# Token attention: which units of maxima stand at the even places, and what VectorE does first in a set

## The chip, the core and the metric

One core of a Trainium2 chip runs the whole program. The metric is the device time of one execution in microseconds (us). TensorE (PE) multiplies matrices into PSUM, VectorE (DVE) and ScalarE (ACT) read PSUM and write back, GpSimd (POOL) adds in SBUF, and SyncE (SP) issues most DMAs. The engines run their own instruction streams in order and meet at semaphores.

## The reference, cut to what matters

A convolution with neighbourhood attention, then token attention, then experts. The change is in token attention, of two images with 2304 tokens and 8 heads each:

```python
q = shape(hidden_states @ wq); k = shape(hidden_states @ wk); v = shape(hidden_states @ wv)
scores = jnp.einsum('bhqd,bhkd->bhqk', q, k)
scores = scores + compute_bias(rel_bias, S, S)
attn = jax.nn.softmax(scores.astype(jnp.float32), axis=-1).astype(scores.dtype)
out = jnp.einsum('bhqk,bhkd->bhqd', attn, v)
```

The bias depends on key minus query alone, and beyond 27 positions (`REACH`) it is one constant on either side. So a tile of scores far from the diagonal needs one number, and only columns near the diagonal need a bias of their own.

## The kernel before, in words

Token attention runs 16 heads (2 images x 8), one after the other, in steps; a step works on the scores of head n and prepares head m = n+1. Tokens are 18 tiles of 128 (`KT`), and 6 bands of 3 tiles (`BANDS`, `CT`). A **slot** is a band of 384 queries against two key tiles; there are 9 slots in a band and 54 in a head. Slots go in **sets** of two, the last of a band alone (`SETS`): 5 sets in a band, 30 in a head, numbered 0 to 29 here.

For each slot TensorE writes scores to `a_s` in two lots, the high products (`a_q_hh`, line 1278) of all slots of the set and then the low products (`a_q_lm`, line 1283). The low products also carry the row's maximum. `a_s` has four PSUM banks, so two slots: before the high products of a slot TensorE waits until the exponentials of the slot two before it are done (line 1276). VectorE adds the near bias to the scores (`add_near`, line 1437), ScalarE takes the exponential into `a_p` (line 1399), and TensorE weighs the values with it (`weigh`, line 1293). ScalarE takes the slots in order. Of the 30 sets, 11 have near adds: 0; 5, 6; 11, 12; 17, 18; 22, 23; 28, 29.

A row's maximum is needed ahead of its scores. It is found from high products alone, in 54 **units** of 128 queries against six key tiles (a group; three groups): `find_max` on TensorE writes `a_m` (line 1267), VectorE adds the near bias there (line 1464), where the unit has one, and reduces `a_m` to `a_tm` (`read_max`, line 1468). `a_m` holds one unit, so TensorE waits with each unit until the one before has been read. One unit goes with each slot. The unit of a set's first slot, the **first maxima**, is found right behind the set's low products; that of its second slot, the **second maxima**, at the start of the next set's turn, behind the `weigh` of the set before. After a band's nine units VectorE joins them (`join_max`), and SP turns the result through HBM into rows of `a_q_lm`. The units of head n run 36 slots (`FIRST_MAX`) ahead, so in slots 0 to 35 they are those of the running head's bands 2 to 5, and from slot 36 on those of the next head's bands 0 and 1.

The twelve projections of the next head (`PROJ`, three matmuls each, line 1260) go to the sets that `PROJ_SET` lists, ahead of their scores; ScalarE rounds them (lines 1382, 1385) and VectorE splits off the rest (lines 1491, 1493). At the third set of each band the output of the band before is projected (line 1301) and divided (lines 1501, 1505).

TensorE's order in a set is: second maxima of the set before, output, projection, scores, first maxima, `weigh` of the set before. VectorE's is: second maxima of the set before, division, split, join, near adds to the scores, first maxima.

Of the kernel before, what the change touches and what calls it, by code (L numbers as in the profile page):

```python
# [26 lines left out]
BANDS = SIDE // BROWS  # L27
# [23 lines left out]
KT = TOK // TILE  # L51
CT = BAND // TILE
# [930 lines left out]
GROUPS = KT // (2 * CT)  # L983
# [2 lines left out]
PROJ = [(1, 0), (1, 1), (0, 0), (1, 2), (1, 3), (1, 4), (1, 5), (0, 1), (0, 2), (0, 3), (0, 4), (0, 5)]  # L986
SETS = [range(PAIRS * c + j, PAIRS * c + min(j + 2, PAIRS)) for c in range(BANDS) for j in range(0, PAIRS, 2)]
SPC = len(SETS) // BANDS
PROJ_SET = [15, 16, 18, 19, 20, 21, 23, 24, 25, 26, 28, 29]
FIRST_MAX = 4 * PAIRS  # L990
QK_SET = 4
KEEP, OUT = 0, 2
# [17 lines left out]
NEAR = [(c, kt) for c in range(BANDS) for kt in range(KT) if near_cols(kt, c)]  # L1010


def max_unit(u):

    c, rest = divmod(u, CT * GROUPS)
    group, r = divmod(rest, CT)
    return CT * c + r, group


def spot(kt):  # L1020
# [33 lines left out]
def attention_stage(env, x_hi, x_lo, tok, v_store, bias_store, max_store, w_head, w_o, w_f, loaded, expert_w):  # L1054
# [5 lines left out]
    with ExitStack() as ctx:  # L1060
# [62 lines left out]
        def weighs(n):  # L1123

            return n is not None and not (isinstance(n, int) and n == N)
# [5 lines left out]
        def chunk_before(n, c):  # L1131

            return (n, c - 1) if c else (n - 1, BANDS - 1)

        def has_before(n, c):
            return left_over(n) if c == 0 else weighs(n)

        def sets(n):

            return range(len(SETS) if not (isinstance(n, int) and n == N) else OUT + 1)  # L1140
# [4 lines left out]
        def half(n):  # L1145

            return n // 2 if isinstance(n, int) else n.number() // 2
# [9 lines left out]
        def unit_at(n, m, a, g):  # L1157

            if g < FIRST_MAX:
                return (n, a, UNITS - FIRST_MAX + g) if weighs(n) else None  # L1160
            return (m, 1 - a, g - FIRST_MAX) if m is not None else None

        def join_at(n, m, a, g):

            if g % PAIRS:
                return None
            c = (g - FIRST_MAX) // PAIRS - 1
            if c < 0:
                return (n, a, BANDS + c) if weighs(n) else None
            return (m, 1 - a, c) if m is not None else None  # L1170
# [83 lines left out]
        def _(pe):  # L1254
# [42 lines left out]
            def output(n, a, c):  # L1297

                pe.wait_ge(s["kept"], BANDS * n + c + 1)
                for k in range(CT):  # L1300
                    mm = pe.matmul(misc[:, 0, k * ZC:(k + 1) * ZC], o_f[:, tile(k)], wo_f[a][:, :], start=True, stop=True)
                mm.then_inc(s["z"], 1)

            def step(n, m, m_next, a):
# [27 lines left out]
                for i in sets(n):  # L1332
# [3 lines left out]
                    if j == OUT and has_before(n, c):  # L1336
# [4 lines left out]
                        output(pn, a if c else b, pc)  # L1341
                    if m is not None and i in PROJ_SET:
                        p = PROJ_SET.index(i)
                        if p == 0:
# [20 lines left out]
        def _(act):  # L1365
# [12 lines left out]
            def project(m, b, i):  # L1378
                which, c = PROJ[i]
                act.wait_ge(s["proj"], 2 * BANDS * m + i + 1)  # L1380
                if which:
                    act.activation(k_hl[b][:, chunk(c)], misc_cols(), ACT.Identity,
                                   bias=cst[:, C_ONE:C_ONE + 1]).then_inc(s["proj_hi"], 1)
                else:
                    act.activation(q_hh[b][:, chunk(c)], misc_cols(), ACT.Copy).then_inc(s["proj_hi"], 1)
# [18 lines left out]
            def step(n, m, m_next, a):  # L1404
# [3 lines left out]
                for i in sets(n):  # L1408
                    c, j = divmod(i, SPC)
                    if m is not None and i in PROJ_SET:  # L1410
                        project(m, b, PROJ_SET.index(i))
                    if weighs(n):
# [12 lines left out]
        def _(dve):  # L1425
# [32 lines left out]
            def read_max(m, b, u):  # L1458

                qt, group = max_unit(u)  # L1460
                dve.wait_ge(s["max"], UNITS * m + u + 1)
                for bank, first, tab, width in near_parts(u):
                    sc = m_ps[:, bank, first:first + width]
                    dve.tensor_tensor(sc, sc, bias_m[b][:, tab:tab + width], ALU.add).then_inc(s["max_near"], 1)  # L1464
                if near_parts(u):
                    dve.wait_ge(s["max_near"], NEAR_MAX[UNITS] * m + NEAR_MAX[u + 1])
                to = tile_max[:, qt, group * 2 * CT:(group + 1) * 2 * CT].rearrange("p (t two) -> p two t", two=2)
                dve.tensor_reduce(to, m_ps[:, :, 0:BAND].rearrange("p b (t x) -> p b t x", x=TILE), AX.X,  # L1468
                                  ALU.max).then_inc(s["max_read"], 1)

            def join_max(m, b, c):

                sides = bias_m[b][:, MUN:MT].rearrange("p (r y) -> p r y", y=SIDES)[:, :, 15 - CT * c:SIDES - CT * c]
                dve.wait_ge(s["max_read"], UNITS * m + CT * GROUPS * (c + 1))
                dve.tensor_tensor(sided[:, :, :], tile_max[:, CT * c:CT * (c + 1), :], sides, ALU.add).then_inc(s["sided"], 1)
                dve.wait_ge(s["sided"], BANDS * m + c + 1)
                if c >= 2 or not isinstance(m, int) or m:
                    dve.wait_ge(s["row_in"], ROWS * BANDS * m + ROWS * (c - 1))
                dve.tensor_reduce(m_neg[:, c % 2, :], sided[:, :, :], AX.X, ALU.max, negate=True).then_inc(s["max_col"], 1)

            def split_proj(m, b, i):
                which, c = PROJ[i]
                dve.wait_ge(s["proj_hi"], 2 * BANDS * m + i + 1)
                if which:
                    tiles = lambda buf: buf.rearrange("p (t x) -> p t x", x=TILE)
                    for part in range(2):

                        low = rows(1 - part)
                        mine = slice((CT * c + part) % 2, CT, 2)
                        to = tiles(k_hl[b][low, chunk(c)])[:, mine, :]  # L1490
                        ins = dve.tensor_tensor(to, tiles(misc[low, 0, 0:BAND])[:, mine, :], to.bitcast(F32), ALU.subtract)
                else:
                    ins = dve.tensor_tensor(q_lm[b][:, chunk(c)], misc_cols(), q_hh[b][:, chunk(c)].bitcast(F32),
                                            ALU.subtract)
                ins.then_inc(s["proj_lo"], 1)

            def divide(n, c):

                dve.wait_ge(s["z"], BANDS * n + c + 1)
                z = misc[:, 0, 0:CT * ZC].rearrange("p (k z) -> p k z", z=ZC)  # L1500
                dve.reciprocal(recip[:, :], z[:, :, P]).then_inc(s["recip"], 1)
                dve.wait_ge(s["recip"], BANDS * n + c + 1)
                if c or not isinstance(n, int) or n:
                    dve.wait_ge(s["added"], BANDS * n + c)
                dve.tensor_tensor(head_out[:, c % 2, :, :], z[:, :, 0:P],  # L1505
                                  recip[:, :].unsqueeze(2).to_broadcast([P, CT, P]), ALU.mult).then_inc(s["out"], 1)

            def split_qk(m):
                dve.wait_ge(s["qk_hi"], 1 * m + 1)
                dve.tensor_tensor(qk_lo[:, :], qk_f[:, :], qk_hi[:, :].bitcast(F32), ALU.subtract).then_inc(s["qk_lo"], 1)  # L1510

            def step(n, m, m_next, a):
                b = 1 - a
                if n is None:
                    split_qk(m)
                def maxima(g):
                    unit = unit_at(n, m, a, g)
                    if unit is not None:
                        of, buf, u = unit
                        if u == 0:  # L1520
                            dve.wait_ge(bm_in[buf], 16 * (half(of) + 1))
                        read_max(of, buf, u)

                for i in sets(n):
                    c, j = divmod(i, SPC)
                    for g in SETS[i - 1][1:] if i else ():
                        maxima(g)
                    if j == OUT and has_before(n, c):
                        divide(*chunk_before(n, c))
                    if m is not None and i in PROJ_SET:  # L1530
                        split_proj(m, b, PROJ_SET.index(i))
                    join = join_at(n, m, a, SETS[i][0])
                    if join is not None:
                        join_max(*join)
                    if weighs(n):
                        if i == 0:
                            dve.wait_ge(bs_in[a], 16 * (half(n) + 1))
                        for g in SETS[i]:
                            add_near(n, a, g)
                    maxima(SETS[i][0])  # L1540
                    if n is not None and m is not None and i == QK_SET:
                        split_qk(m)

            run(dve, step)


# [383 lines left out]
```

## Time and profile before

| | us |
|---|---|
| median of 3 runs | 3256.55 (3253.17 to 3260.98) |
| the profiled execution | 3255.91 |
| its span | 3254.10 |
| TensorE busy | 2854.6 (88%) |
| VectorE busy | 2019.6 (62%) |
| ScalarE busy | 1478.4 (45%) |
| GpSimd busy | 278.6 (9%) |
| reducing maxima, line 1468, 864 times | 826.5 |
| exponentials, line 1399, 912 times | 743.9 |

The profile is of one execution. Its span runs from the first to the last instruction; 1.81 us of the execution lie around it. Shares are means over stages with different limits, so a stage has to be looked at by itself; head 6 of token attention, from 1514.43 us on, is the one looked at most here. The mean granted clock of TensorE is 0.918 of 2.4 GHz.

### The profile page before, as it was taken

To read this page: it belongs to the slowest core of one execution; us is meant where nothing else is said; L and a number is where in the kernel's file an instruction comes from. 1 tells how busy PE (TensorE), PEld (TensorE's weight loads), DVE (VectorE), ACT (ScalarE), POOL (GpSimd) and SP (SyncE) were. 2 spreads that over 40 slices of the span, in tenths; PEclk is the share of its full clock that TensorE was granted. 3 is DMA by queue.
4 is the path that set the end of the run, shared out by engine and by line. 5 is a ranking of instruction groups with operands and counts; after the bars stand their busy time and mean duration, and the time that the engine had idled before them with its cause. 6 is when DMAs were issued, how large, how long until landed. Compare 5 with 4: busy or idle time off the path is not lost. (4 is left out here: it accounts for less than half of the span.)

```text
span 3254.1 us, 53073 instructions
## 1 busy us (share of the span) xinstructions
PE 2854.6 (88%) x16684; PEld 1969.0 (61%) x16684; DVE 2019.6 (62%) x3853; ACT 1478.4 (45%) x2421; POOL 278.6 (9%) x332
## 2 busy tenths in 40 slices
PE   6678949885999999999999999999999986999999
PEld 5667848763455545545545555554555466888888
DVE  4413423324677767767777766776777657777777
ACT  2333324322444444444444544444444445555555
POOL 0000000111000000000000000000000002111111
PEclk9855965686999999999999999999999977999999
DMA  2251054014000000000000000000000000000000
GB/s 77 61 81 24 30 96 59 8 49 168 11 13 3 13 11 11 5 11 13 3 11 13 11 5 11 13 3 11 13 4 8 1 1 1 6 5 5 5 5 5
DMA packets 112844, 71.69 MB, mean 22 GB/s; under 512 B 80128, under 2 KB 106560, under 8 KB 111848
## 3 DMA queue, kind: packets, MB, share of 16 engines
q1 hardware_dynamic: 110056, 59.14, 8.2%
q0 software_dynamic: 2304, 9.44, 2.2%
q8 instruction: 125, 2.05, 0.4%
q14 instruction: 71, 0.58, 0.1%
q10 hardware_dynamic: 288, 0.48, 0.0%
HBM read 47.67 MB, written 21.36 MB: 21 GB/s over the span
## 5 line engine op out<-in xcount | busy, mean ns | idle before, releaser
L1399 ACT ACTIVATE a_p<-a_s,a_bias_s 128x768 f32<-128x768 f32 (+1 forms) x912 | 743.9, 864 | 716.4 <-PE a_s L1283 475.7
L1468 DVE TENSOR_REDUCE a_tm<-a_m 128x6 f32<-128x768 f32 x864 | 826.5, 957 | 234.4 <-PE a_m L1267 220.8
L1293 PE MATMUL a_o<-a_p,a_v 128*64 128x384 f32 x3456 | 666.5, 502 | 0.3 <-ACT a_p L1399 0.3
L1267 PE MATMUL a_m<-a_k_hl,a_q_hh 64*128 64x384 f32 x1728 | 348.9, 400 | 126.0 <-DVE a_tm L1468 109.0
L1278 PE MATMUL a_s<-a_q_hh,a_k_hl 128*128 128x384 f32 x1728 | 414.2, 357 | 7.9 <-issue 6.7
L1267 PEld LDWEIGHTS a_m<-a_k_hl,a_q_hh 64*128 64x128 f32 x1728 | 164.6, 187 | 404.7 <-DVE a_tm L1468 394.6
L1293 PEld LDWEIGHTS a_o<-a_p,a_v 128*64 128x64 f32 x3456 | 205.9, 136 | 253.3 <-issue 242.1
L1278 PEld LDWEIGHTS a_s<-a_q_hh,a_k_hl 128*128 128x128 f32 x1728 | 290.6, 189 | 72.5 <-issue 58.5
L1283 PE MATMUL a_s<-a_q_lm,a_k_hl 64*128 64x384 f32 x1728 | 281.9, 395 | 0.0
L1248 POOL TENSOR_TENSOR tok<-tok,a_ho 128x384 f32<-128x384 f32 x96 | 96.5, 1005 | 1786.2 <-DVE a_ho L1505 1786.2
L1778 DVE SCALAR_TENSOR_TENSOR e_wf<-e_g_ps,e_b,e_wf 128x384 f32<-128x384 f32 x288 | 177.8, 617 | 112.8 <-ACT e_wf L1738 86.4
L1738 ACT ACTIVATE e_wf<-e_h_ps 128x384 f32<-128x384 f32 x288 | 141.8, 492 | 224.6 <-PE e_h_ps L1700 224.6
L519 PE MATMUL n_sc<-n_q,n_k 104*128 104x60 f32 (+3 forms) x768 | 152.9, 374 | 89.5 <-DMA n_k<-qk_store 86.6
L1464 DVE TENSOR_TENSOR a_m<-a_m,a_bias_m 128x128 f32<-128x128 f32 (+2 forms) x640 | 130.1, 244 | 138.5 <-PE a_m L1267 133.9
L1784 DVE TENSOR_TENSOR e_alo<-e_wf,e_ahi 128x384 fp32r<-128x384 f32 x288 | 213.2, 740 | 0.0
L519 PEld LDWEIGHTS n_sc<-n_q,n_k 104*128 104x128 f32 x768 | 152.8, 301 | 94.4 <-DMA n_k<-qk_store 88.1
L1283 PEld LDWEIGHTS a_s<-a_q_lm,a_k_hl 64*128 64x128 f32 x1728 | 133.3, 186 | 121.1 <-issue 121.1
L1437 DVE SCALAR_TENSOR_TENSOR a_s<-a_bias_s,a_s 128x155 f32<-128x155 f32 (+2 forms) x448 | 136.8, 359 | 60.9 <-PE a_s L1283 60.4
L1745 ACT ACTIVATE e_ahi<-e_wf 128x384 fp32r<-128x384 f32 x288 | 148.7, 516 | 0.4 <-DVE e_wf L1778 0.4
L1823 POOL TENSOR_TENSOR t<-t,e_wf 128x384 f32 (+1 forms) x96 | 97.8, 1019 | 449.9 <-DVE e_wf L1792 449.9
L593 ACT ACTIVATE n_p<-n_sc,hscale 128x496 f32<-128x496 f32 x96 | 64.9, 676 | 153.6 <-PE n_sc L519 153.6
L612 DVE TENSOR_TENSOR n_olo<-n_ob,n_ohi 128x384 fp32r<-128x384 f32 x24 | 13.3, 556 | 189.8 <-ACT n_ohi L582 189.7
(231 smaller groups left out, 4241.6 us busy)
## 6 DMA issues: line engine op xcount, KB each, us to landing
n_q<-qk_store POOLq DMA_DIRECT2D x48, 192.0 KB, 14.0
n_k<-qk_store SPq DMA_DIRECT2D x48, 192.0 KB, 13.1
v_store<-v_sb SPq DMA_DIRECT2D x6, 1152.0 KB, 5.1
a_v<-v_store SPq DMA_DIRECT2D x16, 432.0 KB, 4.3
e_wf<-w SPq DMA_DIRECT2D x3, 1536.0 KB, 10.0
a_q_lm<-max_store SPq DMA_DIRECT2D x192, 1.5 KB
t<-x SPq DMA_DIRECT2D x2, 1152.0 KB, 7.2
qk_store<-c_k_hi SPq DMA_DIRECT2D x12, 192.0 KB, 1.9
```

The costliest lines, as they stand in the source:

```text
L519: mm = pe.matmul(dst, k_aug[:, s, tile * TILE:(tile + 1) * TILE], q[:, r:r + nr, col:col + ncol], start=True, stop=True)
L1267: mm = pe.matmul(m_ps[:, k, 0:BAND], q_hh[b][rows(k), tile(qt)], every_other(k_hl[b], k, group), start=True, stop=True)
L1278: pe.matmul(s_ps[:, 2 * (g % 2) + k, 0:BAND], k_hl[a][:, tile(2 * j + k)], q_hh[a][:, chunk(c)], start=True, stop=False)
L1283: mm = pe.matmul(s_ps[:, 2 * (g % 2) + k, 0:BAND], k_hl[a][rows(k), tile(2 * j + k)], q_lm[a][rows(k), chunk(c)], start=False, stop=True)
L1293: mm = pe.matmul(o_ps[k * HALF:(k + 1) * HALF, 0, 0:BAND], vh[a][:, 2 * j + k, :], probs[:, 2 * ring(a, g) + k, :], start=(j == 0), stop=( ...
L1399: ins = act.activation(probs[:, 2 * ring(a, g) + first:2 * ring(a, g) + last, :], s_ps[:, 2 * (g % 2) + first:2 * (g % 2) + last, 0:BAND], ...
L1437: dve.scalar_tensor_tensor(sc, bias_s[a][:, u0:u0 + near[1] - near[0]], bias_s[a][:, side:side + 1], sc, ALU.subtract, ALU.add).then_inc(s ...
L1468: dve.tensor_reduce(to, m_ps[:, :, 0:BAND].rearrange("p b (t x) -> p b t x", x=TILE), AX.X, ALU.max).then_inc(s["max_read"], 1)
L1738: act.activation(silu[:, i % 2, :], h_ps[:, i % 2, 0:BAND], ACT.Silu).then_inc(s["silu"], 1)
L1745: act.activation(a_hi[:, i % A_RING, :], a_f[:, i % A_RING, :], ACT.Copy).then_inc(s["hi"], 1)
L1778: dve.scalar_tensor_tensor(a_f[:, i % A_RING, :], g_ps[:, i % 2, 0:BAND], b3_sb[:, i:i + 1], silu[:, i % 2, :], ALU.add, ALU.mult).then_in ...
L1784: dve.tensor_tensor(a_lo[:, i % A_RING, :], a_f[:, i % A_RING, :], a_hi[:, i % A_RING, :].bitcast(F32), ALU.subtract).then_inc(s["lo"], 1)
```

## The change

Two things. `max_unit` took the units of a band group by group. Now `in_turn` puts the units that have a near bias (`touched`) at the even places of the band's nine, so that they are first maxima of sets, and the others at the odd places and what is left. Because the second unit of head m now needs keys of a later group, `PROJ_SET` has the projections up to the seventh earlier: set 14 gets one, set 23 has none any more. And in VectorE's order the first maxima of a set are read ahead of its near adds to the scores instead of behind them.

```diff
-PROJ_SET = [15, 16, 18, 19, 20, 21, 23, 24, 25, 26, 28, 29]
+PROJ_SET = [14, 15, 16, 18, 19, 20, 21, 24, 25, 26, 28, 29]
...
+def touched(qt, group):
+
+    return any(t // (2 * CT) == group for t in (qt - 1, qt, qt + 1) if 0 <= t < KT)
+
+
+def in_turn(c):
+
+    units = [(CT * c + r, group) for group in range(GROUPS) for r in range(CT)]
+    place = [None] * len(units)
+    spots = [*range(0, len(units), 2), *range(1, len(units), 2)]
+    for at, unit in zip(spots, sorted(units, key=lambda v: (not touched(*v), v[1]))):
+        place[at] = unit
+    return place
+
+
+TURNS = [unit for c in range(BANDS) for unit in in_turn(c)]
+
+
 def max_unit(u):
 
-    c, rest = divmod(u, CT * GROUPS)
-    group, r = divmod(rest, CT)
-    return CT * c + r, group
+    return TURNS[u]
...
+                    maxima(SETS[i][0])
+                    if weighs(n):
                         for g in SETS[i]:
                             add_near(n, a, g)
-                    maxima(SETS[i][0])
```

VectorE, set 0 of a head and the first maxima after it, before (in the names, `a_s` are scores, `a_m` maxima, `a_sd` and `a_mn` the join):

```order
L1475 TENSOR_TENSOR a_sd<-a_tm,a_bias_m 128x54
L1479 TENSOR_REDUCE a_mn<-a_sd 128x3
L1437 SCALAR_TENSOR_TENSOR a_s<-a_bias_s,a_s 128x155
L1437 SCALAR_TENSOR_TENSOR a_s<-a_bias_s,a_s 128x283
L1437 SCALAR_TENSOR_TENSOR a_s<-a_bias_s,a_s 128x155
L1437 SCALAR_TENSOR_TENSOR a_s<-a_bias_s,a_s 128x27
L1464 TENSOR_TENSOR a_m<-a_m,a_bias_m 128x27
L1468 TENSOR_REDUCE a_tm<-a_m 128x2x3 x3
```

The same place now:

```order
L1491 TENSOR_TENSOR a_sd<-a_tm,a_bias_m 128x54
L1495 TENSOR_REDUCE a_mn<-a_sd 128x3
L1480 TENSOR_TENSOR a_m<-a_m,a_bias_m 128x27
L1484 TENSOR_REDUCE a_tm<-a_m 128x2x3
L1453 SCALAR_TENSOR_TENSOR a_s<-a_bias_s,a_s 128x155
L1453 SCALAR_TENSOR_TENSOR a_s<-a_bias_s,a_s 128x283
L1453 SCALAR_TENSOR_TENSOR a_s<-a_bias_s,a_s 128x155
L1453 SCALAR_TENSOR_TENSOR a_s<-a_bias_s,a_s 128x27
L1484 TENSOR_REDUCE a_tm<-a_m 128x2x3
```

The reading of the first unit moved from behind the four near adds to ahead of them.

VectorE, set 12, from the division (`a_rec`, `a_ho`) at its start, before:

```order
L1501 RECIPROCAL a_rec<-a_x 128x3
L1505 TENSOR_TENSOR a_ho<-a_x,a_rec 128x384
L1437 SCALAR_TENSOR_TENSOR a_s<-a_bias_s,a_s 128x155
L1437 SCALAR_TENSOR_TENSOR a_s<-a_bias_s,a_s 128x27
L1468 TENSOR_REDUCE a_tm<-a_m 128x2x3 x2
```

The same place now:

```order
L1517 RECIPROCAL a_rec<-a_x 128x3
L1521 TENSOR_TENSOR a_ho<-a_x,a_rec 128x384
L1480 TENSOR_TENSOR a_m<-a_m,a_bias_m 128x128
L1480 TENSOR_TENSOR a_m<-a_m,a_bias_m 128x54
L1484 TENSOR_REDUCE a_tm<-a_m 128x2x3
L1453 SCALAR_TENSOR_TENSOR a_s<-a_bias_s,a_s 128x155
L1453 SCALAR_TENSOR_TENSOR a_s<-a_bias_s,a_s 128x27
L1484 TENSOR_REDUCE a_tm<-a_m 128x2x3
```

Ahead of the two near adds to scores now stand a reduce and two near adds to maxima, since the unit of this place is another one.

TensorE, sets 13 and 14, from the first maxima of 13 on, before:

```order
L1267 MATMUL a_m<-a_k_hl,a_q_hh 128x384 x2
L1293 MATMUL a_o<-a_p,a_v 64x384 x4
L1267 MATMUL a_m<-a_k_hl,a_q_hh 128x384 x2
L1278 MATMUL a_s<-a_q_hh,a_k_hl 128x384 x2
L1283 MATMUL a_s<-a_q_lm,a_k_hl 128x384 x2
L1267 MATMUL a_m<-a_k_hl,a_q_hh 128x384 x2
```

The same place now:

```order
L1283 MATMUL a_m<-a_k_hl,a_q_hh 128x384 x2
L1309 MATMUL a_o<-a_p,a_v 64x384 x4
L1283 MATMUL a_m<-a_k_hl,a_q_hh 128x384 x2
L1276 MATMUL a_x<-x_hi,a_qkhi 128x384
L1276 MATMUL a_x<-x_hi,a_qklo 128x384
L1276 MATMUL a_x<-x_lo,a_qkhi 128x384
L1294 MATMUL a_s<-a_q_hh,a_k_hl 128x384 x2
L1299 MATMUL a_s<-a_q_lm,a_k_hl 128x384 x2
L1283 MATMUL a_m<-a_k_hl,a_q_hh 128x384 x2
```

The first projection of the next head moved from behind set 14 to ahead of its scores.

## Rows read from the trace of the kernel before

**Rows 1.** Stretches: us, five engines' busy us, TensorE's clock, DMA share, GB/s.

```profile
1514.43:1628.55 114.12, 106.84 (x615) 58.33 (x613) 80.81 (x166) 55.52 (x77) 6.03 (x6) 1.00 0.06 9
1398.56:1514.43 115.87, 109.57 (x613) 59.84 (x613) 80.02 (x164) 55.20 (x76) 6.03 (x6) 0.97 0.06 9
```

**Rows 2.** Waits from 1514.43 to 1628.55: us in total, times, longest.

```profile
ACT a_p L1399 <- DVE a_s L1437: 14.4, 8, 3.0
...
PE a_m L1267 <- DVE a_tm L1468: 6.2, 9, 1.3
...
PEld a_s L1278 <- ACT a_p L1399: 0.4, 2, 0.2
```

**Rows 3.** Timeline, TensorE, head border: start us, us, instruction, idle before.

```profile
1398.56 0.97 PE L1278 MATMUL a_s<-a_q_hh,a_k_hl 128*128 128x384 f32 x4 [2.30 <-issue]
...
1512.44 0.44 PE L1283 MATMUL a_s<-a_q_lm,a_k_hl 64*128 64x384 f32 x2
...
1515.39 0.62 PE L1283 MATMUL a_s<-a_q_lm,a_k_hl 64*128 64x384 f32 x4
...
1515.84 0.34 PE L1267 MATMUL a_m<-a_k_hl,a_q_hh 64*128 64x384 f32 x2
...
1518.26 0.44 PE L1267 MATMUL a_m<-a_k_hl,a_q_hh 64*128 64x384 f32 x2 [1.28 <-DVE a_tm L1468]
...
1519.53 0.62 PE L1283 MATMUL a_s<-a_q_lm,a_k_hl 64*128 64x384 f32 x4
```

**Rows 4.** Timeline, VectorE and ScalarE, sets 29 and 0.

```profile
1513.19 0.79 DVE L1437 SCALAR_TENSOR_TENSOR a_s<-a_bias_s,a_s 128x283 f32<-128x283 f32 x2
...
1513.73 1.05 ACT L1399 ACTIVATE a_p<-a_s,a_bias_s 128x384 f32<-128x384 f32 x2 [1.05 <-DVE a_s L1437]
...
1515.88 1.24 DVE L1437 SCALAR_TENSOR_TENSOR a_s<-a_bias_s,a_s 128x155 f32<-128x155 f32 x4 [0.41 <-PE a_s L1283]
...
1516.71 1.69 ACT L1399 ACTIVATE a_p<-a_s,a_bias_s 128x768 f32<-128x768 f32 x2 [1.93 <-DVE a_s L1437]
```

**Rows 5.** Timeline, near adds to scores in set 28, reading maxima in sets 1 and 2.

```profile
1509.49 0.54 DVE L1437 SCALAR_TENSOR_TENSOR a_s<-a_bias_s,a_s 128x27 f32<-128x27 f32 x2 [0.17 <-PE a_s L1283]
...
1522.60 0.96 DVE L1468 TENSOR_REDUCE a_tm<-a_m 128x6 f32<-128x768 f32 x1
...
1523.48 0.17 DVE L1501 RECIPROCAL a_rec<-a_x 128x3 f32<-128x3 f32 x1
...
1524.08 0.33 PE L1267 MATMUL a_m<-a_k_hl,a_q_hh 64*128 64x384 f32 x2
...
1524.46 0.42 DVE L1464 TENSOR_TENSOR a_m<-a_m,a_bias_m 128x128 f32<-128x128 f32 x2
...
1524.91 0.96 DVE L1468 TENSOR_REDUCE a_tm<-a_m 128x6 f32<-128x768 f32 x1
```

**Rows 6.** Timeline, TensorE, sets 5, 7, 11, 13, 14, 17, 18, 22, 23.

```profile
1533.89 0.62 PE L1283 MATMUL a_s<-a_q_lm,a_k_hl 64*128 64x384 f32 x4
...
1541.59 0.61 PE L1283 MATMUL a_s<-a_q_lm,a_k_hl 64*128 64x384 f32 x4
...
1554.95 0.62 PE L1283 MATMUL a_s<-a_q_lm,a_k_hl 64*128 64x384 f32 x4
...
1562.69 0.62 PE L1283 MATMUL a_s<-a_q_lm,a_k_hl 64*128 64x384 f32 x4
...
1566.91 0.44 PE L1267 MATMUL a_m<-a_k_hl,a_q_hh 64*128 64x384 f32 x2 [0.59 <-DVE a_tm L1468]
...
1578.22 0.62 PE L1283 MATMUL a_s<-a_q_lm,a_k_hl 64*128 64x384 f32 x4
...
1582.65 0.62 PE L1283 MATMUL a_s<-a_q_lm,a_k_hl 64*128 64x384 f32 x4
...
1598.99 0.62 PE L1283 MATMUL a_s<-a_q_lm,a_k_hl 64*128 64x384 f32 x4
...
1602.94 0.62 PE L1283 MATMUL a_s<-a_q_lm,a_k_hl 64*128 64x384 f32 x4
```

## The prediction

> **What bounds the kernel now.** I read the stage before the instructions. One head of token attention takes 114.12 us, TensorE is busy in 106.84 us of it at a granted clock of 1.00, VectorE in 80.81 and ScalarE in 55.52 [rows 1]; there are 16 heads, 56% of the span. So TensorE sets the pace and what counts is each moment in which it waits. The waits of one head [rows 2] say for whom: for VectorE's reading of the maxima, 6.2 us in 9 waits. For ScalarE's exponentials the weight loads of the scores wait 0.4 us, twice; ScalarE in turn waits 14.4 us for VectorE's near adds. The reader should see two queues through VectorE that share an engine: maxima (TensorE writes `a_m`, VectorE reads it, TensorE may overwrite it) and scores (TensorE writes `a_s`, VectorE adds the near bias, ScalarE takes the exponential, TensorE may overwrite it). Today the second is ahead at VectorE and almost never late; the first is late by 6.2 us a head. The change puts the first ahead. What a reader must find out is how much slack the second has.
>
> It has little, because `a_s` holds two slots: the scores of a set may be written only when the exponentials of the set before are through. I measure by the low products of a set (line 1283), which follow both its slots: from one set's low products to the next set's is all that a set takes.
>
> **Prices,** all from one head. Low products to the first maxima 0.45 us (1515.39 to 1515.84) [rows 3]. Maxima to VectorE's first operation on them 0.38 (1524.08 to 1524.46) [rows 5]. Reading one unit: 0.45 for two near adds on maxima (1524.46 to 1524.91), half of that for one, and 0.87 for the reduce until the next operation starts (1522.60 to 1523.48 gives 0.88) [rows 5]; so 0.87, 1.09 or 1.32 with none, one or two. Near adds to scores until the exponential starts: 0.83 for 155+283 columns (1515.88 to 1516.71), 0.54 for 283 alone (1513.19 to 1513.73) [rows 4], 0.57 for 27+155 (0.54 and a start) [rows 5], about half of that for 27. Exponentials: two slots 1.69, one slot half of that, a slot in two halves 1.05 [rows 4]. End of the last exponential to the next low products 0.61 (1514.78 to 1515.39) [rows 3, 4]: the restart of the second slot's scores is in it.
>
> **The two parts of the change, at the four places where near sets stand.** A near add that stood right behind the scores now stands behind the first maxima and their reading. The reordering makes these very units the ones with near adds of their own, so the reading ahead is mostly 1.32.
>
> Head border, sets 29 to 1. In set 29 the adds started at 1513.19 behind a split; now a reading of 0.87 (unit without near bias) goes ahead, the exponentials end at 1515.65, and set 0's low products come at 1516.26, 0.87 late. From there set 0 by the prices: maxima 1516.71, VectorE 1517.09, reading 1.09, adds from 1518.18, exponentials 1519.01 to 1520.70, low products of set 1 at 1521.31. Before: 1519.53 [rows 3]. Loss 1.78. The wait of 1.28 us ahead of set 0's second maxima (1518.26) [rows 3] is gone in this, and it doesn't help: what is late next is the exponential.
>
> Sets 5 to 7. Low products 1533.89 [rows 6]; +0.45+0.38+1.32: adds from 1536.04; slot 10 (27+155) exponential from 1536.61, through at 1537.46, low products of set 6 at 1538.07. Again +2.15: adds from 1540.22; slot 11 in halves 1540.76 to 1541.81, slot 12 to 1542.66, low products of set 7 at 1543.27. Before 1541.59. Loss 1.68.
>
> Sets 11 to 13. 1554.95, adds from 1557.10; slot 20 (27) from 1557.38, two exponentials to 1559.07, low products of set 12 at 1559.68; adds from 1561.83, exponentials 1562.40 to 1564.09, low products of set 13 at 1564.70. Before 1562.69 [rows 6]. Loss 2.01.
>
> Sets 17 to 18. 1578.22, adds from 1580.37, slot 31 1580.94 to 1581.79, slot 32 in halves to 1582.84, low products at 1583.45. Before 1582.65 [rows 6]. Loss 0.80.
>
> Together 6.27 us a head.
>
> **The projections and the rest.** One projection enters between sets 13 and 14 and one leaves ahead of set 23. The three matmuls that enter lie in time that set 14's first maxima spent waiting 0.59 for the reading of a near unit in the odd place (1566.91) [rows 6], which is now a plain one: I cost them at nothing, and about 0.6 if that wait stays. The three that leave free nothing: slot 41 has a near add, 1598.99+2.15+0.28+0.85+0.61 is 1602.88, and set 23's low products stood at 1602.94 anyway. In the other sets both signs occur: first or second maxima that waited for a unit with near adds gain 0.1 to 0.3 (sets 3, 8, 19, 23), and sets whose first unit now has two near adds where it had none lose 0.1 to 0.45 (10, 15, 16, 27). Bounds: below, the 4.9 us of VectorE waits that remain (6.2 less 1.28) cannot all go, since where VectorE first has to split a projection the wait stays; I allow -1.5. Above, +0.7, if only the losses come true. I take -0.5.
>
> Sum: 5.8 us a head, 16 heads, less 0.87 for the first head, which has no border ahead of it: 91 us. The profiled execution took 3255.91 us, within 1 us of the median, so the forecast is 3347. ScalarE, GpSimd and SP issue what they issued; joins keep their places, so the rows of maxima that SP carries leave when they left, or later by the loss with everything else.
>
> **Rivals.**
> (a) It is faster: the exponentials keep their slack, and only the waits for maxima go. Then set 0's second maxima go at 1515.84+0.38+0.22+0.96 and a semaphore's 0.05, 1517.45 instead of 1518.26, a gain of 0.8, set 14's 0.59 goes too, and of the other seven waits, 4.3 us together, perhaps a sixth: about 2 us a head, 32 in all, 3224. It decides whether a set's exponentials end before TensorE comes to the next scores. For it: scores wait for exponentials in 0.4 us of a head today [rows 2]. Against it: in set 12 they would end at 1564.09, and TensorE is at set 13's low products at 1562.69 [rows 6]. The sum would have to be wrong by 2 us in one set.
> (b) The losses also cost clock. The head that ran from 1398.56 took 115.87 us at 0.97, 1.75 more than the one behind it at 1.00 [rows 1], and at its start TensorE had stood still for 2.30 us [rows 3]. The new waits are in pieces of 0.4 to 1.3 us. If they did this to every head, 16 times 1.75 is 28 us more: 3375. Against it: the waits of 6.2 us in one head, up to 1.28 long [rows 2, 3], left it at 1.00. The Trainium skill, "TensorE: Matmul & The Clock Gate", section "A second HAM failure mode: psum-queue depth-cycling", says that frequent short pauses between groups of matmuls can make the clock swing between its levels; by that rule this rival's 3375 would hold, and so far the trace, with its 1.00, does not bear it out.
> (c) Nothing happens within 0.2% (about 6.5 us, what a measurement of this kernel can tell from no change): the maxima gained equal the exponentials lost. It needs the losses at 2.5 us a head instead of 6.3, or another 5 us of gains, more than all waits left.
>
> **How the numbers follow.** Forecast 0.82, rival (a) 0.07, (b) 0.07, (c) 0.04. The forecast's own bounds: if the restart costs 0.1 less at each of seven places and the rest brings -1.5, 4.0 us a head, 3320; if the rest costs +0.7, 7 us, 3367. To that I add a place or so that is hidden better than I see, down to 3305, and rival (b) at the top: 3305 to 3375. Slower 0.89, same 0.04, faster 0.07.
>
> **What would show it.** Right: the weight loads of the scores wait for ScalarE in the changed trace, some 5 to 8 us a head where it was 0.4; ScalarE's waits for near adds grow well over 14.4; waits of maxima for VectorE fall below 6.2; low products of set 13 come 2 us later after those of set 11 (7.74 before), of set 1 after set 29 1.8 us later (7.09 before). Wrong: exponentials of set 12 that end within 2.5 us of its first maxima, or heads of 112 us.

## The result, and the profile after

The changed kernel takes 3366.35 us (median of 4 runs, 3364.10 to 3367.14) against 3255.23: 1.0337 times as long, 95% interval 1.0319 to 1.0355. The forecast was slower, 3347, in a range of 3305 to 3375. Its profiled execution took 3367.14 us, with a span of 3365.3.

The page's groups of scores and exponentials, of the changed kernel (out and operands, count | busy us, mean ns | idle before and what ended most of it):

```profile
L1415 ACT ACTIVATE a_p<-a_s,a_bias_s 128x768 f32<-128x768 f32 (+1 forms) x912 | 748.3, 864 | 886.5 <-DVE a_s L1453 451.5
...
L1294 PE MATMUL a_s<-a_q_hh,a_k_hl 128*128 128x384 f32 x1728 | 449.7, 366 | 84.5 <-ACT a_p L1415 75.2
L1283 PE MATMUL a_m<-a_k_hl,a_q_hh 64*128 64x384 f32 x1728 | 345.6, 396 | 106.2 <-DVE a_tm L1484 89.9
```

The same groups of the kernel before:

```profile
L1399 ACT ACTIVATE a_p<-a_s,a_bias_s 128x768 f32<-128x768 f32 (+1 forms) x912 | 743.9, 864 | 716.4 <-PE a_s L1283 475.7
...
L1267 PE MATMUL a_m<-a_k_hl,a_q_hh 64*128 64x384 f32 x1728 | 348.9, 400 | 126.0 <-DVE a_tm L1468 109.0
L1278 PE MATMUL a_s<-a_q_hh,a_k_hl 128*128 128x384 f32 x1728 | 414.2, 357 | 7.9 <-issue 6.7
```

TensorE now stands 75.2 us ahead of the scores for ScalarE's exponentials, where it had 7.9 us of idle time of any kind, while the wait for maxima has shrunk from 109.0 to 89.9 us and not gone away. ScalarE has the same 912 exponentials of the same length, 864 ns, and spends 451.5 us waiting for near adds.

Stretches of the changed kernel, columns as in [rows 1]: a head in which the clock stayed up and one in which it did not, then sets 1 and 13 of the second, then sets 1 and 13 of another head with the clock up.

```profile
942.45:1062.30 119.85, 109.20 (x615) 57.88 (x613) 80.32 (x166) 55.29 (x76) 6.03 (x6) 1.00 0.05 9
...
1547.44:1670.25 122.81, 112.19 (x615) 58.62 (x613) 80.31 (x166) 55.29 (x76) 6.03 (x6) 0.97 0.05 9
...
1552.98:1559.10 6.12, 5.94 (x26) 2.81 (x27) 2.23 (x5) 2.81 (x4) 0.00 (x0) 0.72 0.00 0
1601.11:1607.21 6.10, 5.93 (x23) 2.74 (x24) 1.97 (x5) 2.43 (x3) 0.00 (x0) 0.72 0.00 0
...
1921.00:1925.68 4.68, 4.46 (x26) 2.43 (x27) 2.24 (x5) 2.81 (x4) 0.00 (x0) 1.00 0.00 0
1967.66:1972.30 4.64, 4.39 (x23) 2.37 (x24) 1.97 (x5) 2.43 (x3) 0.00 (x0) 1.00 0.00 0
```

So there are two losses. A head with the clock up takes 119.85 us where it took 114.12, 5.73 more. And in some heads sets 1 and 13 take 1.45 us more still, at a mean clock of 0.72, that is partly at 1.2 GHz.

Waits of the head from 942.45, which answer to [rows 2]:

```profile
ACT a_p L1415 <- DVE a_s L1453: 28.3, 11, 4.8
...
PEld a_s L1294 <- ACT a_p L1415: 8.7, 13, 1.5
...
PE a_s L1294 <- ACT a_p L1415: 4.7, 12, 1.2
PE a_m L1283 <- DVE a_tm L1484: 4.7, 6, 1.2
```

The maxima gained 1.5 us (6.2 to 4.7); the weight loads of the scores, which waited 0.4, wait 8.7; ScalarE's wait for near adds went from 14.4 to 28.3. TensorE's matmuls (the two PE lines) stand idle 3.2 us longer, 4.7 and 4.7 against 6.2. Their busy time grew by another 2.4 us, 109.20 against 106.84, which fits scores written in two pieces of 0.61 or 0.62 us, as at 1067.83 below, where one of 0.97 did [rows 3].

The border of two heads, timeline of VectorE, ScalarE and TensorE in the changed kernel, which answers to [rows 3, 4]:

```profile
1060.31 0.44 PE L1299 MATMUL a_s<-a_q_lm,a_k_hl 64*128 64x384 f32 x2
...
1061.06 0.95 DVE L1484 TENSOR_REDUCE a_tm<-a_m 128x6 f32<-128x768 f32 x1
...
1061.92 0.80 DVE L1453 SCALAR_TENSOR_TENSOR a_s<-a_bias_s,a_s 128x283 f32<-128x283 f32 x2
...
1062.47 1.05 ACT L1415 ACTIVATE a_p<-a_s,a_bias_s 128x384 f32<-128x384 f32 x2 [1.92 <-DVE a_s L1453]
...
1063.57 0.61 PE L1294 MATMUL a_s<-a_q_hh,a_k_hl 128*128 128x384 f32 x2 [0.66 <-ACT a_p L1415]
...
1064.11 0.62 PE L1299 MATMUL a_s<-a_q_lm,a_k_hl 64*128 64x384 f32 x4
...
1064.57 0.34 PE L1283 MATMUL a_m<-a_k_hl,a_q_hh 64*128 64x384 f32 x2
...
1064.95 0.19 DVE L1480 TENSOR_TENSOR a_m<-a_m,a_bias_m 128x27 f32<-128x27 f32 x1 [1.74 <-PE a_m L1283]
1065.17 0.96 DVE L1484 TENSOR_REDUCE a_tm<-a_m 128x6 f32<-128x768 f32 x1
1066.05 1.23 DVE L1453 SCALAR_TENSOR_TENSOR a_s<-a_bias_s,a_s 128x155 f32<-128x155 f32 x4
...
1066.88 1.69 ACT L1415 ACTIVATE a_p<-a_s,a_bias_s 128x768 f32<-128x768 f32 x2 [3.36 <-DVE a_s L1453]
...
1067.83 0.62 PE L1294 MATMUL a_s<-a_q_hh,a_k_hl 128*128 128x384 f32 x2 [1.20 <-ACT a_p L1415]
...
1069.16 0.62 PE L1299 MATMUL a_s<-a_q_lm,a_k_hl 64*128 64x384 f32 x4
```

Here the whole mechanism stands in a row. Low products of set 0 are written from 1064.11 on. In the kernel before, near adds started 0.49 us behind that (1515.39 to 1515.88) [rows 3, 4], which here would be 1064.60. They start at 1066.05, 1.45 us later: 0.35 of it is the end of the 1.74 us in which VectorE stands idle until the maxima are there, the other 1.10 the reading of the maxima. The exponential follows at 1066.88, and TensorE waits 1.20 us for it.

Low products of sets 5, 6, 7, 11, 12, 13, 17 and 18 of the same head, which answer to [rows 6]:

```profile
963.65 0.62 PE L1299 MATMUL a_s<-a_q_lm,a_k_hl 64*128 64x384 f32 x4
...
967.88 0.62 PE L1299 MATMUL a_s<-a_q_lm,a_k_hl 64*128 64x384 f32 x4
...
973.03 0.62 PE L1299 MATMUL a_s<-a_q_lm,a_k_hl 64*128 64x384 f32 x4
...
986.29 0.62 PE L1299 MATMUL a_s<-a_q_lm,a_k_hl 64*128 64x384 f32 x4
...
991.00 0.62 PE L1299 MATMUL a_s<-a_q_lm,a_k_hl 64*128 64x384 f32 x4
...
996.02 0.62 PE L1299 MATMUL a_s<-a_q_lm,a_k_hl 64*128 64x384 f32 x4
...
1011.83 0.62 PE L1299 MATMUL a_s<-a_q_lm,a_k_hl 64*128 64x384 f32 x4
...
1016.98 0.61 PE L1299 MATMUL a_s<-a_q_lm,a_k_hl 64*128 64x384 f32 x4
```

| low products | before | after | loss | forecast |
|---|---|---|---|---|
| set 29 to 1 | 7.09 | 8.85 | 1.76 | 1.78 |
| set 5 to 7 | 7.70 | 9.38 | 1.68 | 1.68 |
| set 11 to 13 | 7.74 | 9.73 | 1.99 | 2.01 |
| set 17 to 18 | 4.43 | 5.15 | 0.72 | 0.80 |

### The profile page after: what moved, and what is told of

The parts are those of the page before. It is cut to its first block and busy times, and to the rows that moved or that the text cites. A ratio compares the mean times of both kernels' runs of the same rounds, so it can differ in the third digit from the quotient of the medians.

```text
span 3365.3 us, 53073 instructions
## 1 busy us (share of the span) xinstructions
PE 2905.2 (86%) x16684; PEld 1964.0 (58%) x16684; DVE 2012.0 (60%) x3853; ACT 1474.0 (44%) x2421; POOL 278.4 (8%) x332
## 5 line engine op out<-in xcount | busy, mean ns | idle before, releaser
L1415 ACT ACTIVATE a_p<-a_s,a_bias_s 128x768 f32<-128x768 f32 (+1 forms) x912 | 748.3, 864 | 886.5 <-DVE a_s L1453 451.5
L1309 PE MATMUL a_o<-a_p,a_v 128*64 128x384 f32 x3456 | 684.0, 513 | 0.3 <-ACT a_p L1415 0.3
L1294 PE MATMUL a_s<-a_q_hh,a_k_hl 128*128 128x384 f32 x1728 | 449.7, 366 | 84.5 <-ACT a_p L1415 75.2
L1283 PE MATMUL a_m<-a_k_hl,a_q_hh 64*128 64x384 f32 x1728 | 345.6, 396 | 106.2 <-DVE a_tm L1484 89.9
L1294 PEld LDWEIGHTS a_s<-a_q_hh,a_k_hl 128*128 128x128 f32 x1728 | 282.8, 189 | 200.9 <-ACT a_p L1415 141.4
L1730 PE MATMUL e_z_ps<-e_ahi,e_whi 128*128 128x384 f32 x288 | 107.2, 372 | 25.4 <-DVE e_alo L1801 25.4
```

Of the source, the lines that this page charges most:

```text
L1283: mm = pe.matmul(m_ps[:, k, 0:BAND], q_hh[b][rows(k), tile(qt)], every_other(k_hl[b], k, group), start=True, stop=True)
L1294: pe.matmul(s_ps[:, 2 * (g % 2) + k, 0:BAND], k_hl[a][:, tile(2 * j + k)], q_hh[a][:, chunk(c)], start=True, stop=False)
L1309: mm = pe.matmul(o_ps[k * HALF:(k + 1) * HALF, 0, 0:BAND], vh[a][:, 2 * j + k, :], probs[:, 2 * ring(a, g) + k, :], start=(j == 0), stop=( ...
L1415: ins = act.activation(probs[:, 2 * ring(a, g) + first:2 * ring(a, g) + last, :], s_ps[:, 2 * (g % 2) + first:2 * (g % 2) + last, 0:BAND], ...
L1730: mm = pe.matmul(z_ps[:, e % 2, 0:BAND], ws[2][:, i, :], a[:, i % A_RING, :], start=(f == 0 and k == 0), stop=(f == FT - 1 and k == 2))
```

## The experiments

Two theories. Mine: near adds behind the reading of maxima make exponentials late, and these hold the scores. First rival: the places of the units did it. Second rival, from the prediction: reading maxima earlier is a gain. And the clock had to be settled: does it fall behind the new waits? The ratios are to the kernel before on the same chip.

**Units and projections as in the change, VectorE's order as before:**

```diff
-                    maxima(SETS[i][0])
                     if weighs(n):
                         for g in SETS[i]:
                             add_near(n, a, g)
+                    maxima(SETS[i][0])
```

> Units and projections placed as in the change, but VectorE reads a set's first maxima behind its near adds again. Theory (the near adds wait behind the reading of the first maxima, and so the exponentials and the next set's scores come late): near sets lose nothing but what the units themselves cost, about 1 us a head (0.45 in set 15 and some 0.1 to 0.4 where the first unit now has two near adds, against what sets 3, 8, 14 and 19 gain), so 3255 + 17 = 3272 us, within 3255 to 3290. The weight loads of the scores wait for the exponentials under 1 us a head. Rival (the places of the units are the cause, whatever VectorE does first): near the changed kernel, above 3330.

Measured 3278.81 us, 1.0066 (1.0050 to 1.0083). In a head the weight loads of the scores again wait 0.4 us for exponentials, but TensorE waits longer for maxima, 8.1 us against 6.2. From the waits of this kernel, head from 1632.83:

```profile
PE a_m L1283 <- DVE a_tm L1484: 8.1, 12, 1.4
...
PEld a_s L1294 <- ACT a_p L1415: 0.4, 2, 0.2
```

So the places of units and projections cost some 22 us of the 111 and are not the main cause; this is a loss of its own kind. Units with near adds are now first maxima in sets where VectorE has near adds to scores as well.

**VectorE's order alone,** units and projections as before (the same lines moved the other way in the kernel before).

> Units and projections as before, only VectorE's order changed: first maxima ahead of the near adds. Theory: most of the loss, about 3.8 us a head (set 0 to 1 and 12 to 13 lose over 1 us each, set 23 gains 0.4, since its maxima were held by near adds): 3255 + 61 = 3316 us, and up to 20 more if TensorE's clock falls here too as it does in some heads of the changed kernel. The rival that the units' places are the cause expects 3255, unchanged.

Measured 3333.42 us, 1.0226 (1.0209 to 1.0243). The scores' wait is back. From the waits of the head from 2496.5, in which the clock fell too (to 2614, 1.6 us short of its end):

```profile
PEld a_s L1278 <- ACT a_p L1399: 7.6, 13, 1.5
...
PE a_s L1278 <- ACT a_p L1399: 3.9, 9, 1.3
PE a_m L1267 <- DVE a_tm L1468: 3.9, 8, 0.9
```

The order is the larger part. Of heads 1 to 14 only the one from 2378.86 kept the clock: it takes 117.64 us where the same head before took 113.76, so the order costs 3.9 us a head, as expected, or 62 of the 76 us; falls of the clock, in set 1 of the other heads (table below), are the likely rest. In that head the waits for maxima went from 5.9 to 3.9 us, so reading the maxima earlier did free TensorE there; the scores' wait takes more than that back. The two parts alone sum to 98 us, together they cost 111. That the reading ahead of the near adds is longer with the units moved would fit, but how much of the 13 us it makes is not shown: the clock falls at other places, too.

**All near adds to scores left out,** in the changed kernel and in the kernel before:

```diff
 def near_cols(kt, chunk):
 
+    return None
```

> The changed kernel with all near adds to scores left out (the near bias is missing from the scores). Then VectorE's order cannot matter to the exponentials, and what is left of the change is the reading of maxima. Theory: 3.2 us a head below the kernel before, 3205 us, and no stretch at half clock in the heads; against the kernel before with the same adds left out within 0.3% of it. Rival (reading maxima earlier is a gain of 2 us a head by itself, which the exponentials hide): 30 us below that one.

> The kernel before with all near adds to scores left out (the near bias is missing from the scores). It is the base for the changed kernel without them. Theory: 3.0 us a head less than the kernel before, 3207 us: sets 0, 6, 11, 17 and 23, in which the near adds stood ahead of the reading of the first maxima, get 0.2 to 0.9 us shorter each.

Measured 3223.64 and 3214.39 us, 0.9896 (0.9880 to 0.9913) and 0.9875 (0.9858 to 0.9891). Against the kernel before of the same chip the changed kernel without near adds gains 33.4 us and the kernel before without them 40.8. The two intervals overlap, so the 7 us between them are not clear of noise; 30 us the other way would be. The times that I expected were 19 and 7 us too low. The clock fell in neither, but for heads 3, 5 and 11, which begin behind a stall at the loop's end.

What this settles is less than the rival asked. With no near adds to scores there is nothing in either kernel that VectorE could do ahead of the first maxima or behind them, so the two differ in the places of units and projections alone, and these hide no gain of 30 us. Whether the earlier reading would gain if the exponentials stayed on time, this pair can't show. That something was there to free shows in the run with the order alone, by 2.0 us of waits a head, and the 40.8 us that the kernel before gains without near adds may hold some of it, beside the earlier exponentials.

**The near adds of set 12 alone left out of the changed kernel:**

```diff
     d = (kt - CT * chunk) * TILE
+    if chunk == 2 and kt in (8, 9):
+        return None
```

> The changed kernel with the near adds of slot 22 (the only ones in set 12) left out, so that its exponentials wait for the scores alone; the near bias is missing there. Theory: set 12 falls from 5.02 to about 4.0 us and set 13 from 4.65 to 4.2, 1.5 us a head or 24 us, and the stretch at half clock that six heads of the changed kernel have in set 13 (6.1 us instead of 4.65) goes with the wait ahead of it, about 9 us more: 3333 us. Rival (the clock falls whatever TensorE waits for): sets 13 of 6.1 minus 0.5 us remain, 3342. Rival (the exponentials are not what holds the scores): 3366, unchanged.

Measured 3346.78 us, 1.0269 (1.0251 to 1.0286). Stretches of this kernel, a head and its sets 1 and 13:

```profile
1906.06:2025.95 119.89, 110.34 (x615) 58.25 (x613) 79.91 (x164) 55.35 (x76) 6.04 (x6) 0.99 0.06 9
1911.60:1917.74 6.14, 5.97 (x26) 2.81 (x27) 2.23 (x5) 2.81 (x4) 0.00 (x0) 0.72 0.03 1
1958.77:1962.97 4.20, 4.13 (x25) 2.43 (x24) 2.86 (x5) 1.69 (x2) 0.00 (x0) 1.00 0.00 0
```

Set 13 is 4.20 to 4.23 us in every head with the next head's maxima: what the exponentials cost there, 0.45 us, is gone, and so are all the falls of the clock in it. What is left above the 3.54 us of the kernel before is there without the new order, too (4.20 in the run with units and projections alone, in which the projection of set 14 stands at its end). But the total fell by 20 us, not 33, since the clock now falls in set 1 of nearly every head.

**VectorE's order of before in sets 0 and 29 alone,** the rest as changed:

```diff
-                    maxima(SETS[i][0])
+                    first = i not in (0, 29)
+                    if first:
+                        maxima(SETS[i][0])
...
+                    if not first:
+                        maxima(SETS[i][0])
```

> The changed kernel with VectorE's order of before in sets 0 and 29 alone, so that the exponentials at the border of two heads are as early as before. Theory: set 0 goes from 5.54 to 4.2 us and set 1 from 4.68 to 4.25, 1.8 us a head or 29 us; and TensorE's clock, which in half of the heads of the changed kernel falls in set 1 behind the wait at the border, stays up there, another 10 us: 3327 us. It may still fall in set 13, where the wait stays. Rival (the falls in set 1 go with something else, such as the start of a head): set 1 of 6.1 us minus 0.4 stays in some heads, 3337.

Measured 3327.33 us, 1.0218 (1.0200 to 1.0236), as expected to a microsecond, which is in part luck: a head with the clock up became 1.72 us shorter (119.85 to 118.13), where 1.8 was expected, but the clock fell in more sets 13 than in the changed kernel, seven of heads 1 to 14 instead of five. Stretches: a whole head, then a set 1 and a set 13 of the next.

```profile
941.28:1059.41 118.13, 108.67 (x614) 57.88 (x613) 80.54 (x166) 55.31 (x77) 6.03 (x6) 1.00 0.06 9
1063.61:1067.84 4.23, 4.19 (x29) 2.48 (x27) 2.89 (x5) 1.84 (x3) 0.00 (x0) 1.00 0.00 0
1109.83:1115.93 6.10, 5.93 (x24) 2.72 (x24) 1.97 (x5) 2.43 (x3) 0.00 (x0) 0.72 0.01 1
```

Duration of set 1 / set 13 in heads 1 to 14, from the start of its high products to the next set's, in the trace of each kernel:

```
before            1:4.12/3.54 2:4.12/3.56 3:5.69/3.54 4:4.12/3.54 5:5.45/3.54 6:4.12/3.54 7:4.12/3.53 8:4.12/3.54 9:4.12/3.56 10:4.14/3.54 11:4.14/3.56 12:4.13/3.56 13:4.14/3.57 14:4.12/3.54
after             1:4.68/4.64 2:4.67/4.65 3:6.06/4.65 4:4.69/4.64 5:5.73/4.65 6:6.12/6.10 7:6.13/6.13 8:6.15/6.09 9:4.68/4.64 10:6.15/6.07 11:6.09/4.65 12:4.67/4.64 13:6.13/6.12 14:4.68/4.64
border undone     1:4.23/4.65 2:4.23/6.10 3:6.05/4.65 4:4.23/6.10 5:4.25/4.65 6:4.24/4.65 7:4.23/6.10 8:4.24/4.65 9:4.23/4.65 10:4.23/6.10 11:6.05/4.65 12:4.23/6.08 13:4.23/6.10 14:4.24/6.08
order alone       1:6.14/3.99 2:6.16/3.99 3:5.71/3.99 4:7.50/3.99 5:6.09/3.99 6:6.10/3.99 7:6.09/3.99 8:6.12/3.99 9:6.17/3.99 10:6.18/4.00 11:5.80/4.00 12:7.51/3.99 13:4.57/3.99 14:6.09/3.99
no near in set 12 1:4.67/4.21 2:5.82/4.23 3:5.97/4.21 4:7.43/4.23 5:6.09/4.20 6:7.51/4.20 7:6.13/4.21 8:6.13/4.20 9:6.14/4.21 10:6.17/4.21 11:6.11/4.21 12:6.10/4.23 13:7.48/4.21 14:4.67/4.22
```

Take the wait away at one of the two places, and the clock stays up there: set 1 with the border undone (heads 3 and 11, which begin behind a stall at the loop's end, apart), set 13 with no near adds in set 12. At the other place it then still falls, in more heads than before. So these falls come from what the new order does at each of the two places. Two things are not shown. One is what of it counts. Set 0 of the changed kernel has three waits, 0.66 and 1.20 us for exponentials and 0.49 for maxima. Their sum alone does not decide: set 13 falls behind 1.10 us of waits in set 12 (0.17 and 0.93, both for exponentials), while 1.28 us for maxima in set 0 of the kernel before left set 1 alone. And a wait for exponentials is not always needed: with the units at places 5, 3, 8, 1 (below) set 1 of head 13 took 6.02 us, with the clock down, behind 1.12 us of waiting for maxima alone. The other is what decides in which heads: heads 6 and 9 of the changed kernel have the same waits at the border, one with 6.12 and one with 4.68 us behind them.

**Can the idea be turned round?** The near units at the odd places, second maxima, and VectorE's order of before:

```diff
-    spots = [*range(0, len(units), 2), *range(1, len(units), 2)]
+    spots = [*range(1, len(units), 2), *range(0, len(units), 2)]
```

> The mirror of the change: units with a near bias take the odd places (second maxima of a set), VectorE's order is that of the kernel before, projections as in the change. Theory: in near sets VectorE then has near adds to scores and a plain unit first, so the reading of the first maxima is 0.45 us shorter, and the reading with near adds lies under the next set's scores: 1.6 us a head less than before, 3229 us. Rival (the maxima's place doesn't matter, only the order in VectorE): 3255.

Measured 3236.70 us, 0.9937 (0.9920 to 0.9953): a gain, 18.5 us against the kernel before of the same chip, where I expected 26.

**The projections spread, by themselves in the kernel before, with the odd places, and with the places 5, 3, 8, 1:**

```diff
-PROJ_SET = [14, 15, 16, 18, 19, 20, 21, 24, 25, 26, 28, 29]
+PROJ_SET = [8, 9, 13, 14, 16, 18, 19, 21, 24, 26, 28, 29]
...
-    spots = [*range(1, len(units), 2), *range(0, len(units), 2)]
+    spots = [5, 3, 8, 1, 0, 2, 4, 6, 7]
```

> The kernel before with nothing but the projections spread over sets 8, 9, 13, 14, 16, 18, 19, 21, 24, 26, 28, 29. Theory: it takes the waits of sets 14 (0.7 us ahead of the first maxima), 15, 20 and 25 in part, 2.5 us a head: 3215 us. Rival (spreading pays only with the units moved): 3255.

> As the mirror, and the twelve projections spread: sets 8, 9, 13, 14, 16, 18, 19, 21, 24, 26, 28, 29, so that the short sets of each band, in which TensorE reaches the next maxima soonest, have a projection's matmuls ahead of them. Theory: sets 14, 15, 20, 25, where VectorE has a split, a join and a reading in a row, stop holding TensorE: 3.9 us a head less than before, 3193 us. Rival (each split only holds TensorE at another place): 3229, as the mirror without it.

> As the one with spread projections, but the near units of a band at places 5, 3, 8, 1 instead of 1, 3, 5, 7. Theory: the last place of a band has no second maxima behind it, so that a near unit there holds nobody: 4.6 us a head less than before, 3182 us. Rival (no difference between the odd places): 3193.

Measured 3229.45 (0.9917, 0.9899 to 0.9935), 3210.94 (0.9858, 0.9840 to 0.9877) and 3195.01 us (0.9812, 0.9794 to 0.9829). The signs and the order are as expected; the sizes were 13 to 18 us too large. The places 5, 3, 8, 1 are worth 16 us against 1, 3, 5, 7; they change the last place and the turn of the near units at once, so what the last place alone is worth is not shown.

**A table of units, and the changed order in sets 18 and 23 alone,** projections spread as above:

```diff
-TURNS = [unit for c in range(BANDS) for unit in in_turn(c)]
+TURNS = [
+         (0, 1), (0, 0), (0, 2), (1, 0), (1, 2), (2, 2), (1, 1), (2, 1), (2, 0),
+         (5, 2), (4, 1), (3, 1), (3, 0), (3, 2), (4, 0), (4, 2), (5, 1), (5, 0),
+         (8, 0), (6, 2), (6, 0), (8, 1), (7, 1), (8, 2), (7, 2), (7, 0), (6, 1),
+         (11, 0), (10, 0), (10, 2), (9, 1), (9, 2), (10, 1), (11, 2), (9, 0), (11, 1),
+         (13, 1), (12, 0), (14, 0), (14, 2), (13, 0), (12, 2), (12, 1), (14, 1), (13, 2),
+         (16, 0), (17, 2), (15, 0), (15, 1), (17, 1), (16, 2), (16, 1), (17, 0), (15, 2)]
...
-                    maxima(SETS[i][0])
+                    first = i in (18, 23)
+                    if first:
+                        maxima(SETS[i][0])
...
+                    if not first:
+                        maxima(SETS[i][0])
```

> A table of units instead of a rule: near units at odd places and at the last of a band, and in each set with near adds to scores plain first maxima; projections spread as in the runs before; VectorE reads the first maxima ahead of the near adds in sets 18 and 23 alone, where a projection's split stands ahead of both. Theory: against the places 5, 3, 8, 1 another 0.8 us a head, 5.3 us a head less than before: 3173 us. Rival (what is left is the loop border and TensorE's own work): 3195, as the rule.

Measured 3185.63 us, 0.9790 (0.9773 to 0.9808), again 13 us above what I expected, and faster than both kernels. A head of it, and its waits:

```profile
1702.17:1811.44 109.27, 105.46 (x615) 58.19 (x613) 80.72 (x166) 55.11 (x77) 6.03 (x6) 1.00 0.07 10
```

```profile
PE a_m L1289 <- DVE a_tm L1490: 3.2, 7, 1.1
...
PEld a_s L1300 <- ACT a_p L1421: 0.7, 2, 0.5
```

Both queues through VectorE are short of waits now, where the change had shortened one and lengthened the other.

## Why the prediction was right, and where it missed

**What bounds the kernel.** That the second queue, scores to exponentials, has little slack held: 0.4 us of waiting became 8.7 us a head, a little over the 5 to 8 that I named. Near adds held ScalarE 28.3 us instead of 14.4, and the waits for maxima fell below 6.2, to 4.7, as named. That the order does most of this is shown by the runs with either part alone.

**The four places.** The prices carried: 1.76, 1.68, 1.99 and 0.72 us in the table above, against 1.78, 1.68, 2.01 and 0.80. By single sets, too: low products of sets 6 and 12 came 4.23 and 4.71 us behind those of 5 and 11, by the prediction 4.18 and 4.73. What is late next was named rightly, too: the exponentials.

**The rest of a head.** -0.5 taken; 5.73 less the four places' 6.15 is -0.42. The prediction chose that number between two bounds and did not add it up, so that it came so close is in part luck.

**The sum.** 5.8 us a head was forecast and 5.73 measured with the clock up. Times 16, less the first head's 0.87, that is 91 us and 3347. The measured 3366 also lies beside the 3367 that the prediction had as its bound with the clock unchanged; only the trace tells that the rest of a head came out at -0.42 and the clock made the difference.

**What missed: the clock.** The sum took it as unchanged. Rival (b) was set aside because a wait of 1.28 us had left the clock at 1.00 [rows 2, 3]; that row was no evidence for waits at another place. Five of heads 1 to 14 (6, 7, 8, 10, 13) have both sets 1 and 13 about 1.45 us longer, 14.5 us in all; set 1 of head 11 and sets 1, 13 and 18 of the last head add four such falls. Fourteen times 1.45 is 20 us, which is the size of the 19 between 3347 and 3366. Heads 3 and 5, which begin behind a stall at the loop's end, have falls in both kernels. The rival, too, was wrong in its price: not 1.75 in each head but 2.9 in a third of them. The Trainium skill's rule that was named there ("TensorE: Matmul & The Clock Gate", section "A second HAM failure mode: psum-queue depth-cycling"), frequent short pauses that make the clock swing, now agrees with the trace, though not in every head: 0.72 in those sets, 1.00 around them, and 1.00 in other heads with the same pauses.

**The rivals on the other side,** (a) and (c), fell with the result: the exponentials did not keep their slack. Rival (a) was right that earlier reading shortens the waits for maxima, by 1.5 us a head here and by 2.0 with the order alone.

## What to carry to other kernels

An engine that serves two queues has to be ordered by which of them has slack, and the wait table names only the one that is late today: follow the other one from its producer to the buffer that it frees before you put it second. An operation that others wait for should not stand behind one that still waits for its input or has time, as the near adds of set 0 did here for 1.45 us. And where new pauses of TensorE are forecast, carry a term for its clock.

## What was not expected of the hardware

Waits of 0.66, 0.49 and 1.20 us in set 0, or of 0.17 and 0.93 us in set 12, were enough for the granted clock to go to half for part of the next set (mean 0.72, 1.45 us longer), in some heads and not in others with the same waits to the hundredth. In the kernel before, a wait of 1.28 to 1.36 us ahead of maxima at the same border never did that in heads 6 to 14. When the wait was taken away at one of the two places, the clock fell more often at the other: in set 1 of 12 of heads 1 to 14 instead of 8, in set 13 of seven instead of five.
